# The last tile worked on its live parts, and the last node blocks of the second layer written out

**Trace summary.** One profiled execution on the slowest core, in us unless ns is written; L12 is line 12 of the kernel. 1 busy time (PEld: TensorE's weight loads), 2 busy tenths in 40 slices (PEclk: granted clock), 3 DMA queues, 4 the chain that ended last, 5 costly groups with the idle time before them and its releaser, 6 DMA issues. The chain is left out here.

```text
span 2226.6 us, 51324 instructions
## 1 busy us (share of the span) xinstructions
PE 2072.6 (93%) x13516; PEld 1916.2 (86%) x13516; DVE 1528.9 (69%) x3255; ACT 1051.9 (47%) x2630; POOL 1517.5 (68%) x1614
## 2 busy tenths in 40 slices
PE   8799999999999999999798799899899898999798
PEld 7699999999999999999797688788788787787687
DVE  7699999999999999999576344444445444544454
ACT  3588888888888888888465111111111111111111
POOL 4777777777777777776000777777777777777774
PEclk9899999999999999999899555655655656555655
DMA  9855555555555555554332233333333333333332
GB/s 340 286 156 153 156 156 156 156 156 156 155 155 155 156 156 156 156 155 128 80 102 77 78 83 83 84 82 84 83 83 83 82 83 84 84 83 82 83 83 48
DMA packets 191583, 276.04 MB, mean 124 GB/s; under 512 B 43027, under 2 KB 147014, under 8 KB 189990
## 3 DMA queue, kind: packets, MB, share of 16 engines
q0 software_dynamic: 63680, 156.86, 26.0%
q1 hardware_dynamic: 126006, 115.41, 17.7%
q10 hardware_dynamic: 1840, 3.09, 0.4%
HBM read 247.43 MB, written 27.75 MB: 124 GB/s over the span
## 5 line engine op out<-in xcount | busy, mean ns | idle before, releaser
L1439 POOL DMA_INDIRECT ga<-p_t,ia x784 | 744.2, 949 | 409.6 <-issue 211.3
L570 POOL DMA_INDIRECT ga<-a_t,ia x768 | 733.1, 955 | 237.9 <-issue 234.0
L1634 ACT COPY ga<-psum 128x512 f32<-128x512 f32 x196 | 114.7, 585 | 858.4 <-PE psum L1546 858.4
L780 PE MATMUL psum<-wm_hi,h_hi 128*128 128x256 f32 x1568 | 451.5, 288 | 0.6 <-DVE m_lo L996 0.5
L781 PE MATMUL psum<-wm_lo,h_hi 128*128 128x256 f32 x1568 | 434.5, 277 | 0.0
L782 PE MATMUL psum<-wm_hi,h_lo 128*128 128x256 f32 x1568 | 434.0, 277 | 0.0
L1683 DVE TENSOR_TENSOR_SCAN ga<-rel,ga,psum 128x512 f32<-128x512 bf16 x196 | 250.7, 1279 | 195.2 <-PE psum L1537 193.4
L1555 PEld LDWEIGHTS psum<-bias,ga 128*128 128x128 f32 x1568 | 345.2, 322 | 0.7 <-DVE bias L1691 0.7
L1555 PE MATMUL psum<-bias,ga 128*128 128x64 f32 x1568 | 342.1, 397 | 0.3 <-issue 0.3
L1537 PE MATMUL psum<-diag,ga 128*128 128x128 f32 x784 | 207.5, 416 | 101.9 <-DMA ga<-p_t,ia 101.7
L864 ACT ACTIVATE m_hi<-psum 128x512 fp32r<-128x512 f32 x392 | 234.1, 597 | 132.2 <-DVE psum L990 121.4
(11 more groups left out here) (177 smaller groups left out, 3347.3 us busy)
## 6 DMA issues: line engine op xcount, KB each, us to landing
rel<-pen_t SPq DMA_DIRECT2D x196, 128.0 KB, 3.0
rel<-rel_t SPq DMA_DIRECT2D x192, 128.0 KB
win<-bb_t SPq DMA_DIRECT2D x384, 64.0 KB
ga<-a_t,ia POOLq DMA_INDIRECT x784
ga<-p_t,ia POOLq DMA_INDIRECT x784
bb_t<-bb_s SPq DMA_DIRECT2D x12, 1024.0 KB, 10.4
a_t<-a_s SPq DMA_DIRECT2D x12, 512.0 KB, 6.3
xa<-in_x SPq DMA_DIRECT2D x50, 64.0 KB, 1.8
```

Of the source, the lines that this page charges most:

```text
L570: pool.indirect_dma_start(ga[:, s, j, :], None, a_t, bass.IndirectOffsetOnAxis(ap=ia[:, s, j:j + 1], axis=0)).then_inc(s_g[s], 16)
L780: pe.matmul(out, h1_hi[:, q, k, here], wm2_hi[:, k, :], start=(jj == 0 and k == 0), stop=False)
L1439: pool.indirect_dma_start(gp[:, s, j, :], None, p_t, bass.IndirectOffsetOnAxis(ap=ia[:, s, j:j + 1], axis=0)).then_inc(s_g[s], 16)
```

**Old kernel.**

| | us or share |
|---|---|
| median of 3 runs (lowest, highest) | 2229.57 (2229.51, 2229.74) |
| the profiled execution, its own time | 2228.34 |
| its span | 2226.6 |
| TensorE busy | 2072.6 (93%) |
| GpSimd busy | 1517.5 (68%) |
| VectorE busy | 1528.9 (69%) |
| ScalarE busy | 1051.9 (47%) |
| granted TensorE clock over the span | 0.787 of full speed |

**Task.**

```python
# layer 1: an edge MLP, the mean over a node's edges, a node MLP
h = relu(concat(x[src], x[dst]) @ Wm1 + bm1)
h = relu(h @ Wm2 + bm2)
agg = segment_sum(h @ Wm3 + bm3, dst) / clip(count, 1)
x = layernorm(x + (x + relu(concat(x, agg) @ Wn1 + bn1) @ Wn2 + bn2))
# layer 2: a linear edge message, the maximum over a node's edges, a node MLP
msgs = x[dst] @ Wd + x[src] @ Ws + edge_weight * ww + bm
agg = where(deg > 0, segment_max(msgs, dst), 0)
x = layernorm(x + relu(x @ W1a + agg @ W1b + b1) @ W2 + b2)
```

**Change tried.** In both layers the last tile (number 195) handles two parts and not four in every operation from the gather to the sum; tile numbers that are loop registers keep all four. The final iteration of layer 2 and what came after it are now one written-out sequence `last()` on each engine: `node_message` of block k-1 (k = 48) is issued after tile 193 and the `update` of block k-2 after tile 194, both ahead of the last tile; the node message of block k stands ahead of the last `select`; blocks k-1 and k are interleaved, block k with a PSUM bank of its own (`last_hu`), and its output row tile has a second slot.

```diff
+LIVE = -(-(E - (TILES - 1) * T) // P)
...
+def parts(t):
+
+    return LIVE if isinstance(t, int) and t == TILES - 1 else G
...
-                            for j in range(G):
+                            for j in range(parts(t)):
...
-                    for c in range(2):
+                    for c in range(parts(t) // 2):
...
-                            relu2_short(t, s, 1)
+                            if parts(t) > 2:
+                                relu2_short(t, s, 1)
...
-                    for i in range(IT, NR + 3):
-                        for s in range(U):
-                            step(i, s, False)
+                            step(i, s)
+                    for i in range(PEEL):
+                        body(i)
+                    with eng.Fori(PEEL, IT - 1) as i:
+                        body(i)
+                    last()
...
+                def own_part(k, out):
+                    pe.matmul(out[:, 0:P], w1[:, 0, :], cols(zt_all, k), start=True, stop=False)
+
+                def sum_part(k, out):
+                    pe.wait_ge(s_at, k + 1)
+                    pe.matmul(out[:, 0:P], w1[:, 1, :], at[:, :], start=False, stop=True).then_inc(s_h_ps, 1)
+
+                def update(k, out):
+                    pe.wait_ge(s_hn, k + 1)
+                    pe.matmul(out[:, 0:D], hn[:, :], w2[:, :], start=True, stop=True).then_inc(s_u_ps, 1)
+
+                def node_message(k):
+                    ztb, lit = cols(zt_all, k), cols(flag_h, k, 1)
+                    at_least(pe, s_at, k)
+                    pe.matmul(n_q[:, P:2 * P], lit.to_broadcast([P, P]), ident_h[:, :], start=True, stop=True)
+                    pe.matmul(n_q[:, 0:D], wd_s[:, 0, :], ztb, start=True, stop=True).then_inc(s_q_ps, 1)
...
+                def last():
+                    t, k = TILES - 1, NR - 1
+                    for s in range(U - 1):
+                        message(t - 3 + s, s, ww3, wt3)
+                        transpose_out(t - 4 + s, (s - 1) % U)
+                        select(t - 5 + s, (s - 2) % U)
+                        if s == 1:
+                            at_least(pe, s_y, k - 2)
+                            own_part(k - 2, n_hu)
+                            sum_part(k - 2, n_hu)
+                            node_message(k - 1)
+                        if s == 2:
+                            update(k - 2, n_hu)
+                    message(t, U - 1, ww3, wt3)
+                    transpose_out(t - 1, U - 2)
+                    select(t - 2, U - 3)
+                    transpose_out(t, U - 1)
+                    select(t - 1, U - 2)
+                    node_message(k)
+                    select(t, U - 1)
+                    pe.wait_ge(s_y, k - 1)
+                    own_part(k - 1, n_hu)
+                    sum_part(k - 1, n_hu)
+                    own_part(k, last_hu)
+                    sum_part(k, last_hu)
+                    update(k - 1, n_hu)
+                    update(k, last_hu)
...
+                def last():
+                    k = NR - 1
+                    for s in range(U):
+                        if s == 0:
+                            deviation(k - 3)
+                        if s == 2:
+                            hidden(k - 2, n_hu)
+                        if s == 3:
+                            deviation(k - 2)
+                        turned(TILES - U + s, s % 2)
+                    hidden(k - 1, n_hu)
+                    hidden(k, last_hu)
+                    deviation(k - 1)
+                    deviation(k)
...
+                def last():
+                    t, k = TILES - 1, NR - 1
+                    for s in range(U - 1):
+                        scan(IT - 1, s)
+                        choose(t - 3 + s, s % 2)
+                        add(t - 6 + s, (s - 3) % 2)
+                        if s == 0:
+                            gathered(k - 2, t - 5)
+                        if s == 1:
+                            normed(k - 3)
+                        if s == 2:
+                            residual(k - 2)
+                            summed(k - 2, n_hu)
+                    scan(IT - 1, U - 1)
+                    add(t - 3, (t - 3) % 2)
+                    choose(t, t % 2)
+                    add(t - 2, (t - 2) % 2)
+                    gathered(k - 1, t - 1)
+                    normed(k - 2)
+                    residual(k - 1)
+                    add(t - 1, (t - 1) % 2)
+                    add(t, t % 2)
+                    gathered(k, TILES)
+                    summed(k - 1, n_hu)
+                    residual(k)
+                    normed(k - 1)
+                    summed(k, last_hu)
+                    normed(k)
```

More of the change, by code:

```diff
@@ L696, in _, with turned @@
                 pe.wait_ge(s_bl, NG)
-                def turned(banks, r, s, h, start, stop, part=0):
-                    for j in range(G):
+                def turned(banks, r, s, h, start, stop, part=0, n=G):
+                    for j in range(n):
                         at = H * part + P * h
                         last = pe.matmul(banks[h][:, P * j:P * j + P], r[:, s, j, at:at + P], ident,
-                                         is_transpose=True, start=(start and j == 0), stop=(stop and j == G - 1))
+                                         is_transpose=True, start=(start and j == 0), stop=(stop and j == n - 1))
                     return last
@@ L755, in pre_short @@
                 def pre_short(t, s):
-                    q = s % 2
+                    q, n = s % 2, parts(t)
                     pe.wait_ge(s_sel, t + 1)
@@ L786, in segment_sum @@
                 def segment_sum(t, r, s):
-                    q, out = s % 2, seg_ps[s // 2]
-                    pe.wait_ge(s_mlo, 2 * t + 2)
+                    q, out, n = s % 2, seg_ps[s // 2], parts(t)
+                    pe.wait_ge(s_mlo, 2 * t + n // 2)
                     pe.wait_ge(s_pick, t + 1)
                     at_least(pe, s_add, 2 * r - 2)
-                    for j in range(G):
+                    for j in range(n):
                         pe.matmul(out[:, 0:W2], pick0[:, q, j, :], m_hi[:, q, j, :], start=(q == 0 and j == 0), stop=False)
                         last = pe.matmul(out[:, 0:H], pick0[:, q, j, :], m_lo[:, q, j, :], start=False,
-                                         stop=(q == 1 and j == G - 1))
+                                         stop=(q == 1 and j == n - 1))
                     last.then_inc(s_seg, 1)
@@ L852, in relu1_short @@
                 def relu1_short(t, s):
-                    q = s % 2
+                    q, n = s % 2, P * parts(t)
                     at_least(act, s_u, 2 * t - 2)
@@ L873, in distance @@
                     at_least(act, s_pick, t)
-                    for j in range(G):
+                    for j in range(parts(t)):
                         act.activation(apart[:, j, :], lane[:, :], ACT.Abs, bias=slot[:, bass.ds(t * G + j, 1)] if not isinstance(t, int) else slot[:, t * G + j:t * G + j + 1]).then_inc(s_apart, 1)
                 def choose(t, s):
-                    act.wait_ge(s_apart, t * G + G)
+                    n = parts(t)
+                    act.wait_ge(s_apart, t * G + n)
                     at_least(act, s_seg, t - 1)
-                    act.activation(pick0[:, s % 2, :, :], apart[:, :, :], ACT.Relu, bias=one[:, :], scale=-1.0).then_inc(s_pick, 1)
+                    act.activation(pick0[:, s % 2, 0:n, :], apart[:, 0:n, :], ACT.Relu, bias=one[:, :], scale=-1.0).then_inc(s_pick, 1)
                 def short():
@@ L1024, in body @@
                                 selection(i + (s + 2) // U, t + 2, (s + 2) % U)
-                            add_bias(t, 1)
+                            if parts(t) > 2:
+                                add_bias(t, 1)
                             message_low(t, s)
@@ L1357, in program @@
             pre, back = bank[0:2], bank[2:4]
+            assert NR == IT and LIVE == 2
             mg = tmp("mg", [P, D])
@@ L1392, in either, with merged @@
                     long()
-            def merged(eng, step):
+            def merged(eng, step, last):
                 def run():
@@ L1437, in gathers @@
                     pool.sem_inc(s_turn, 1)
-                    for j in range(G):
+                    for j in range(parts(t)):
                         pool.indirect_dma_start(gp[:, s, j, :], None, p_t, bass.IndirectOffsetOnAxis(
                             ap=ia[:, s, j:j + 1], axis=0)).then_inc(s_g[s], 16)
-                def step(i, s, tiles):
-                    if tiles:
-                        gathers(i, s)
+                def last():
+                    for s in range(U):
+                        gathers(IT - 1, s)
                 def part(i, s):
@@ L1468, in long @@
                         blocks(i)
-                either(pool, merged(pool, step), long)
+                either(pool, merged(pool, gathers, last), long)
             @block.sync
@@ L1495, in result, with step @@
```

(89 more changed lines are left out.)

36 lines of the change are left out of this document (19 added, 17 removed).

**Predicted.** The prediction took two exposed chains at the layers' ends as what changes, the other 48 iterations issuing the same work. Layer 1's 2.6 and layer 2's 4.2 sum to 6.8 us saved, so 2222.8 us, range 2219.0 to 2226.5.

**Effect.** Change in run time: -0.31%.

The changed kernel took 2221.22 us (median of 7 runs, 2219.05 to 2224.08) beside 2229.51 us for the kernel before in 7 runs. The ratio is 0.9969 with a 95% interval of 0.9960 to 0.9978: 6.9 us less, between 4.9 and 8.9. (The two medians lie 8.3 us apart and the two means 7.4; the 6.9 us go by the ratio.) The forecast was 2222.8 us, 6.8 us less.

A forecast was written before the change was run, and what follows sets the result against it.

The forecast's parts named there:

- Layer 1: End of layer 1: 12 products, half the segment sum and a few tenths go, 2.6 us (2 to 3.3).
- 4.2 for layer 2: End of layer 2: 1.0 us by the end of the last select plus 3.2 us from there to the last row.
- the last wait: End of layer 1, after the segment sum's products: the first half's chain started earlier, shorter operations give a few tenths.
- The last tile of layer 2: Up to the last select: 0.5 us gained to the last transposes, half-width work, 1.0 us by the select's end.
- The last two node blocks: Blocks 47 and 48, last select to last output row: overlap cuts 9.8 to about 6.6 us, 3.2 us less.
- The writes out at the end stay the same: Kernel end: the writes out were claimed unchanged.
- The way to the other side: Layer 2: one tenth of TensorE's clock lost in another 55.7 us slice costs some 9 us; chance of slower 0.05.

**Why the prediction was right in the sum, and wrong in three of its terms.**

The change made the kernel 6.9 us faster (4.9 to 8.9), because the two ends of its layers are chains of single waits with nothing beside them, and it shortened both. The traces divide it as follows: the way out of layer 1 is 1.7 us shorter, the last tile of layer 2 up to its last select 3.0 us, the last two node blocks 3.2 us; the end of the kernel behind the last row is 1.0 us longer. That is 6.9 us. (Layer 1 is the mean of three traces of kernels with the short last tile, 13.55 us where the full tile has 15.27; it leaves out the first trace of the changed kernel, with 14.88, since one branch took 5.0 and not 3.3 us there, which did not come again when the same kernel was traced once more. Layer 2 is the mean of three traces of the changed order with the short tile against one of the kernel before.) The forecast was 2.6 for layer 1 and 4.2 for layer 2, no loss at the end, 6.8 together. That it met 6.9 is luck: its errors of -0.9, +2.0 and -1.0 us cancelled, and the measured time is known only to 2 us to either side; the same pair of kernels timed again gave 8.7 us (6.0 to 11.6). In timed runs the live parts of layer 1 alone gave 0.2 us (from 1.8 more to 2.4 less), those of layer 2 alone 4.2 (2.2 to 6.2), the written-out order alone 1.8 and 2.2 us in two tries (each 2 to either side), 6.2 to 6.6 in all.

**Layer 1, forecast 2.6 us, measured 1.7: mis-sized.** That half of the 24 products (1.4 us) and half of the segment sum (0.5) go was right: 1.33 and 0.48 us. The forecast added several tenths for the last wait, since the first half's bias, ReLU and low part had started earlier than the second half's. But without the second half's products there is nothing for them to run beside: from the last product to the last segment sum it is 2.43 us as before. Shorter operations ahead gave 0.5 us, and the chain up to the last segment product shrank from 11.91 to 9.61 us. Of these 2.3 us, 0.6 were lost at the barrier to the node stage, which the forecast did not count: TensorE's pause there grew from 3.36 to 3.97, 3.98 and 3.99 us in three kernels with the short tile. Half of it is VectorE's: its last adds now queue behind those of the tiles before, and the calculations of the degrees stand behind them; from the last segment product to their end it is 3.34 us and not 3.05. The other half lies in GpSimd's two steps of the barrier, here of the kernel before and of the changed kernel traced again (min/median/max ns, start of the first and of the last):

```profile
L493 POOLq EVENT_SEMAPHORE  x2: 17/17/17, 1069.1 to 1069.2; - x2
```

```profile
L499 POOLq EVENT_SEMAPHORE  x2: 17/17/17, 1067.1 to 1067.5; - x2
```

They stand 0.08 us apart in all four traces with the full tile and 0.41 us apart in all four with the short one; why, no run shows. TensorE's own way out of the branch, 3.3 us or more, now ends at most a few tenths ahead of VectorE's, and in one of these kernels, where it took 3.6 us, level with it.

**The last tile of layer 2, forecast 1.0 us, measured 3.0 (17.52 us from tile 194's last gather to the last select, 15.10, 14.80 and 13.66 in three traces): mis-sized.** That two gathers fewer take the landing off the path was right; the kernel before waited 1.56 us for it, the changed one not at all. The forecast gave 0.5 us up to the last tile's transposes; they came 0.64, 0.95 and 2.08 us earlier. It had let TensorE spend 1.8 us on the node message and the update that were put ahead of the last tile; in the chain they take 0.64 and 0.53. The 2.08 us belong to the trace whose granted clock was 0.87 between 2180 and 2195 us, so part of them is the clock's; the other two traces give 2.4 and 2.7 us for the whole stretch. From the transposes to the last select the forecast gave 1.0 us more, but its sum takes 1.0 for both steps together, so that its own 0.5 is not in it. Measured it is 6.61 us and not 8.39, 1.8 less: 0.4 in the transposes, 0.95 in the transposes back and the wait behind them, 1.0 in the selects, against 0.6 for the node message that now stands there. The live parts were what did this: with the old order and the short tile the stretch was 12.85 us, about 14 without the higher clock at its end (an estimate from the pace of its selects), and with the written-out order and full tiles at the lower clock 17.32 us, TensorE waiting 3.58 us for the gathers.

**The last two node blocks, forecast 9.8 to 6.6 us, measured 9.84 to 6.69: right in size.** Blocks 47 and 48 now overlap up to their updates, and a single buffer holds block 48 back at the end. It was `y` and not `hn` or `at`, which the forecast named: the update of block 48 waits 0.52 us for `hn`, but is through at 2214.75 us, and its sum on VectorE begins at 2215.47, behind the norm of block 47:

```profile
2214.99 0.35 DVE o L1777
...
2215.47 0.30 DVE y L1788
```

This is read from the times; no run gave `y` a second slot. The live parts are not needed for the gain: with full tiles the last blocks took 6.40 and 6.59 us.

**"The writes out at the end stay the same": failed, 1.0 us.** From the last output row to the end of the span it is 2.8 to 3.0 us in the three kernels with the old order and 3.8 to 4.1 in all five executions with the new one. The trace shows where the time lies. DMA activity of the kernel after between 2218 and 2218.15 us, and between 2218.9 and 2220.2:

```profile
DMA packets 1, 0.02 MB, mean 109 GB/s; under 512 B 0, under 2 KB 0, under 8 KB 0
## 3 DMA queue, kind: packets, MB, share of 16 engines
q8 instruction: 1, 0.02, 60.5%
```

```profile
DMA packets 9, 0.00 MB, mean 3 GB/s; under 512 B 1, under 2 KB 9, under 8 KB 9
## 3 DMA queue, kind: packets, MB, share of 16 engines
q1 hardware_dynamic: 9, 0.00, 2.7%
```

One packet of 16 KB of code starts at 2218.07 us, just ahead of the last row's store, and takes 1.45 us (60.5% of 16 engines' 0.15 us). Nine of the store's 144 packets start from 2219.51 on, over half a microsecond after the others, when that packet is through. The single packets in the traces say the same of all five executions with the new order: the first of the nine late ones starts within 0.03 us of the end of the code packet. Nine is a sixteenth of 144, what one of 16 DMA engines would have if they share the store evenly. In the kernel before, and in the two others with the old order, the code packet comes as the store ends or after it, and no packets are late; DMA activity of the kernel before between 2225.4 and 2225.7 us:

```profile
DMA packets 1, 0.02 MB, mean 55 GB/s; under 512 B 0, under 2 KB 0, under 8 KB 0
## 3 DMA queue, kind: packets, MB, share of 16 engines
q8 instruction: 1, 0.02, 19.7%
```

The nearest taken branch is TensorE's: it leaves layer 2 at 2213.9 us, 3.4 us before the last row is ready, and in the kernel before at 2220.9, 2.7 us before it; in all eight traces the code packet starts 4.0 to 4.7 us behind this branch. That the fetch then meets the store is read from the times; no run moved the one against the other, so this cause is argued and not shown.

**The way to the other side, a tenth of clock in one slice costing 9 us: wrong in its price.** Two rows of busy time between 1400 and 1600 us, first of the kernel before, then of the kernel after (start:end, length, busy us and count for TensorE's products, its weight loads, VectorE, ScalarE and GpSimd, then the granted clock, DMA share and GB/s):

```profile
1400.00:1600.00 200.00, 178.84 (x770) 154.84 (x770) 98.17 (x238) 28.03 (x60) 151.22 (x161) 0.57 0.33 83
```

```profile
1400.00:1600.00 200.00, 172.05 (x770) 149.40 (x769) 98.79 (x239) 28.03 (x60) 151.42 (x160) 0.60 0.32 83
```

With clocks of 0.57 and 0.60 the same 770 products were done in the same 200 us. TensorE was only busy for longer; the gathers, one every 1.25 us, set the pace. Nor does a whole tenth show: in stretches of 50 us from 1250 to 2150 us the clock lies between 0.50 and 0.67 in these two traces, and GpSimd does 40 or 41 instructions in every one of them. The clock counts at the end of layer 2, where the gathers have ended.

**What to carry to other kernels.**

At the end of a stage each engine's work is exposed, and it pays to leave out padding there that costs nothing in the loop; sum it by the chain from the last load to the last store. When half of a pipelined pair is taken away, the fill of the other half becomes visible: count the part that ran beside it as lost. When the ends of two kernels are compared whose loops scatter by several us, measure between marks within one trace, take the same kernel's trace twice before a pause in it is explained, and look at the granted clock of the stretch.

**What the runs showed of the hardware.**

- Leaving a layer by a taken branch costs TensorE's sequencer 3.3 us or more (3.30 to 3.85 in seven traces at layer 1 and 4.99 in one, 3.3 to 3.9 at layer 2), VectorE and ScalarE 0.04 to 0.05 us. In the same microseconds single packets of 16 KB of the kind "instruction" run in the DMA queues. This agrees with the Trainium skill, page "Runtime: NRT & Kernel Launch", section "Instruction fetch mechanics": code comes by DMA in blocks of 16 KiB, and a taken branch out of the blocks that are at hand has to wait for its target's block.
- Such a fetch and the stores appear to share a DMA engine: in the five executions where both fell together, nine of the last store's 144 packets started only when the code packet ended, and the end of the kernel came 1.0 us later; in the three where they did not, none was late. No run isolates this.
- The granted clock of TensorE rose from 0.50 to 1.00 near the end of layer 2 in one execution and not in another of the same kernel (the written-out order with full tiles: 1.00 and 0.50 between 2205 and 2211 us, after ten microseconds with TensorE busy for 10.00 us at 0.54 in the one and for 6.15 us at 0.84 in the other; the changed kernel: 0.61 and 0.87 between 2180 and 2195 us). Eight selects took 1.81 us at the lower level and 1.00 us at the upper, and the last tile's work from its transposes to the last select 8.26 and 5.48 us in these two traces of one kernel.
- The barrier between the layers held GpSimd's two steps 0.08 us apart in four traces and 0.41 us apart in the four of kernels whose last tile was short; its cause is open.
